# Moving the third score pass, the greater-of and its sums to other steps of an attention loop

### What is the reference?

```python
attn_exp   = softmax(causal(q @ k1.T * SCALE))
attn_noise = softmax(causal(q @ k2.T * SCALE))
attn  = attn_exp - sigmoid(lambda_logit) * attn_noise
denom = maximum(sum(abs(attn), -1), 1e-06)
out   = (attn / denom) @ v
x     = x + out.reshape(B, T, D) @ Wo.T
```

### What does the change do?

The third pass starts its units at steps 43 to 48 of a quad in place of 40, 41, 42, 44, 45, 46, and the greater-of, tied to it, follows two steps later as before. The sums of the greater go to steps 48, 50, 51 and 51, and stand in TensorE's step behind the second pass and ahead of the other sums, the third pass and the first pass. Their semaphore counts each of the four column blocks, and the first exponentials of a block wait for that block of the quad three before. The copy after the last quad comes two steps later with `USUM_AT[-1]`.

```diff
@@ -75,9 +75,9 @@
 TURN_MAX, SCORES_T, SUM_LAG = 13, 17, 2
 SUMS_DONE = SCORES_T + SLOTS - 1 + SUM_LAG
 COPY_SUMS, BACK, COEF, LOG, TURN_LOG = [SUMS_DONE + k for k in (1, 2, 3, 4, 7)]
-T_AT = [40, 41, 42, 44, 45, 46]
+T_AT = [43, 44, 45, 46, 47, 48]
 U_AT = [t + 2 for t in T_AT]
-USUM_AT = [45, 47, 48, 49]
+USUM_AT = [48, 50, 51, 51]
 LOAD_AHEAD = 6
 FINISH = 2 * SLOTS + BACK + 2
 
@@ -969,8 +969,7 @@
                     ins = pe.matmul(sums[32 * a:32 * (a + 1), j * P:SEQ], ones9[:, n // (NQ - 1), :],
                                     exps(0, n)[:, J_AT[j] + a * W:J_AT[j] + (a + 1) * W],
                                     start=n == NQ - 2 and j == 0, stop=n >= NQ - 2 and j == BPB - 1, skip_group_check=True)
-                if j == BPB - 1:
-                    ins.then_inc(usum_p, 1)
+                ins.then_inc(usum_p, 1)
 
             xo = obT
 
@@ -994,16 +993,17 @@
             def step_pe(pe, g):
                 if scores_at(g):
                     scores_t_pe(pe, *scores_at(g))
+
+                for j in range(BPB):
+                    n = quad_at(g, USUM_AT[j])
+                    if n is not None:
+                        usum_pe(pe, n, j)
                 if sums_at(g):
                     sums_pe(pe, *sums_at(g))
                 if scaled_at(g):
                     scaled_pe(pe, *scaled_at(g))
                 if g < NQ * SLOTS:
                     scores_pe(pe, g)
-                for j in range(BPB):
-                    n = quad_at(g, USUM_AT[j])
-                    if n is not None:
-                        usum_pe(pe, n, j)
                 n = quad_at(g, TURN_MAX)
                 if n is not None:
                     pe.wait_ge(mp_p, n + 1)
@@ -1059,8 +1059,8 @@
             def exp_act(a_, n, s):
                 w, items = SLOT[s]
                 j, W = BPB - w, w * P
-                if s == 0 and n >= E1_SLOTS:
-                    a_.wait_ge(usum_p, n - E1_SLOTS + 1)
+                if n >= E1_SLOTS and items[0] == (0, 0):
+                    a_.wait_ge(usum_p, BPB * (n - E1_SLOTS) + j + 1)
                 if s == 2 and n >= E2_SLOTS:
                     a_.wait_ge(sums_p, n - E2_SLOTS + 1)
                 st, h = items[0]
@@ -1114,7 +1114,7 @@
                     exp_act(a, *scores_at(g))
                 n = copied_at(g)
                 if n is not None:
-                    a.wait_ge(sums_p, n + 1) if n < LAST else a.wait_ge(usum_p, NQ)
+                    a.wait_ge(sums_p, n + 1) if n < LAST else a.wait_ge(usum_p, BPB * NQ)
                     if n >= 1:
                         done(a, "back", n - 1)
                     a.copy(oT[:], sums[:]).then_inc(oT_d, 1)
```

### What did one profiled run look like?

The page is one execution under the profiler, slowest core; times in us unless marked ns, Lnnn a source line. Parts: engine busy times, 40 slices in busy tenths (PEclk is TensorE's granted clock), DMA queues, the critical chain, the costliest instruction groups (busy, mean ns, idle before and its releaser), DMA issues.

```text
span 711.5 us, 13280 instructions
## 1 busy us (share of the span) xinstructions
PE 516.0 (73%) x4314; PEld 243.9 (34%) x4314; DVE 406.5 (57%) x817; ACT 359.8 (51%) x627; POOL 354.9 (50%) x586
## 2 busy tenths in 40 slices
PE   2429983159998878898887788888788875417992
PEld 1418881012332223233232222322222331217782
DVE  3542222066679858877867587788587445342232
ACT  1005451204675766775757557757558763104451
POOL 6633432304445557555665666545565658322342
PEclk9999995556999999999999799999789885557996
DMA  7635543432110031110022101101100003225664
GB/s 222 116 97 161 173 138 87 146 121 92 48 37 19 22 127 49 36 38 17 24 82 89 53 5 35 38 7 34 52 6 2 5 3 95 70 45 145 179 176 134
DMA packets 49988, 53.83 MB, mean 76 GB/s; under 512 B 8184, under 2 KB 35328, under 8 KB 49920
## 3 DMA queue, kind: packets, MB, share of 16 engines
q1 hardware_dynamic: 47168, 47.32, 23.2%
q0 software_dynamic: 2496, 5.13, 2.1%
q10 hardware_dynamic: 256, 0.53, 0.5%
HBM read 34.93 MB, written 18.71 MB: 75 GB/s over the span
## 4 chain that ended last, share of the span: by engine, by line
PE 43%; DVE 17%; POOL 13%; ACT 9%; DMA 7%; issue 7%; SPq 3%; POOLq 0%; ACTq 0%; DVEq 0%
DVE NM L1193 8%; PE sums L956 7%; PE pair L595 6%; PE pair L606 6%; DVE arena L1220 5%; PE pair L911 4%; PE sums L969 4%; PE pair L895 4%; PE pair L925 4%; ACT arena L1076 3%; POOL rows_by_expert L497 3%; POOL arena L1325 2%; POOL arena L1340 2%; DMA arena<-in_L_ffn_w_dram 2%; ACT arena L1085 2%
## 5 line engine op out<-in xcount | busy, mean ns | idle before, releaser
L1193 DVE TENSOR_REDUCE NM<-pair 128x2 f32<-128x1024 f32 (+3 forms) x176 | 196.3, 1123 | 121.4 <-PE pair L911 120.9
L1076 ACT ACTIVATE arena<-pair 128x1024 f32<-128x1024 f32 (+1 forms) x160 | 150.5, 943 | 46.1 <-PE pair L925 43.8
L1325 POOL TENSOR_SCALAR_AFFINE_SELECT arena<-arena 128x512 f32<-128x512 f32 x128 | 92.3, 729 | 105.8 <-ACT arena L1076 77.2
L1220 DVE TENSOR_TENSOR arena<-arena 128x1024 f32<-128x1024 f32 (+1 forms) x96 | 109.3, 1143 | 19.6 <-POOL arena L1340 19.6
L956 PE MATMUL sums<-arena,VE 128*32 128x128 f32 (+3 forms) x1024 | 101.7, 484 | 12.0 <-POOL arena L1325 9.1
L1085 ACT ACTIVATE arena<-pair 128x1024 f32<-128x1024 f32 (+1 forms) x96 | 84.9, 891 | 36.5 <-PE pair L939 32.6
L1340 POOL TENSOR_SCALAR_AFFINE_SELECT arena<-arena 128x256 f32<-128x256 f32 (+1 forms) x96 | 63.7, 664 | 56.4 <-ACT arena L1085 56.3
L658 POOL DMA_INDIRECT rows_by_token<-arena,home x46 | 43.9, 955 | 84.3 <-DVE arena L645 81.7
L911 PE MATMUL pair<-stack 48*128 48x128 bf16 (+3 forms) x512 | 70.5, 324 | 18.4 <-DMA stack<-stacks 18.4
L895 PE MATMUL pair<-maskb,identb 128*128 128x128 bf16 (+2 forms) x352 | 62.7, 263 | 24.4 <-DVE NM L1193 23.2
L925 PE MATMUL pair<-stack 54*128 54x128 bf16 (+3 forms) x512 | 68.7, 317 | 13.3 <-ACT arena L1076 7.5
(11 more groups left out here) (183 smaller groups left out, 569.8 us busy)
## 6 DMA issues: line engine op xcount, KB each, us to landing
arena<-in_L_ffn_w_dram SPq DMA_DIRECT2D x46, 256.0 KB, 2.7
stack<-stacks SPq DMA_DIRECT2D x96, 96.0 KB
stacks<-parts SPq DMA_DIRECT2D x12, 384.0 KB, 2.5
stacks<-parts SPq DMA_DIRECT2D x12, 256.0 KB, 2.7
arena<-rows_by_expert SPq DMA_DIRECT2D x46, 64.5 KB
arena<-rows_by_token SPq DMA_DIRECT2D x8, 256.0 KB, 3.8
stacks<-parts SPq DMA_DIRECT2D x12, 128.0 KB, 2.5
X<-in_L_attn_x_dram SPq DMA_DIRECT2D x4, 256.0 KB, 3.5
```

The source lines that it names most:

```text
L1076: a_.activation(of_pars(st, h, len(items)), o[:, :, 0:len(items) * W], ACT.Exp).then_inc(pair_a, 1)
L1193: v.tensor_reduce(NM[:, n % 2].rearrange("p (b g i) -> p b g i", b=2, i=BPB)[:, :, at:at + m, w - 1], pair[:, AT_PAIR["s", g] % 3, :, 0:m ...
L1220: v.tensor_tensor(e1, e1, e2c, ALU.max).then_inc(u_d, 1)
L1325: return pool.affine_select(out=e, in_=e, compare_op=ALU.is_ge, fill=0.0, base=0, pattern=[[0, 4], [1, P]], channel_multiplier=-1)
```

### How long did it take before?

| | before |
|---|---|
| runs, us | 724.94, 729.41, 714.94 |
| median, us | 724.94 |
| the profiled execution's own time, us | 713.3 |
| its span in the trace, us | 711.5 |
| mean granted TensorE clock | 0.864 |
| busy: TensorE, VectorE, ScalarE, GpSimd | 73%, 57%, 51%, 50% |

### Faster or slower?

Change in run time: +3.4%.

| | before | changed |
|---|---|---|
| median, us | 720.41 (5 runs, 714.94 to 729.41) | 746.38 (5 runs, 738.15 to 746.73) |
| ratio, 95% interval | | 1.0345 [1.0287, 1.0402]: slower |
| the profiled execution's own time, us | 713.3 | 738.15 |
| its span in the trace, us | 711.5 | 736.3 |
| mean granted TensorE clock of the span | 0.864 | 0.842 |

The profiled execution of the changed kernel is the fastest of its five (738.15 us), and that of the kernel before, 713.3 us, is faster than all five of its runs; the two spans lie 24.8 us apart, the medians 26.0. The ratios and their intervals are taken from executions in each kernel's faster state alone and are not exactly the quotients of the medians.

A forecast was written before the change was run, and what follows sets the result against it. In the attention loop no engine was taken as full; TensorE leads, and its 51 us of holes can be won. A quarter recovered, 13 us, less 5 us given back, nets 8 us less: 717 us, range 702 to 733.

The forecast's parts named there:

- ScalarE's and VectorE's crowded steps become flatter: Attention loop: ScalarE's steps 8 and 9 lose one 891 ns exponential; VectorE's 1143 ns greater-of leaves steps 9, 10 and 0.
- pair buffers come free earlier: Attention loop: flatter ScalarE and VectorE steps empty the three pair buffers sooner; part of the 13 us recovered.
- TensorE's 51 us of holes: TensorE's waits in 160 to 550 us: 23.4 before masks, 12.5 and 5.8 before score passes, 9.3 before sums; a quarter recovered.
- the copies as ScalarE's load: Loop steps 8 and 9: ScalarE's copies of the sums and back make these its fullest; they lose one exponential, 891 ns.
- VectorE's 2.3 us in steps 1 to 6: Attention loop: greater-of (1143 ns) spreads over steps 1 to 6, making each some 2.3 us of VectorE work.
- The 5 us given back for the sums of the greater: TensorE's loop steps: last greater-of one step before its sum, sum ahead of scores; loses 0.3 us in each of 16 rounds.
- whose bunching the prediction saw and put at nothing: TensorE's steps 4, 6 and 7: sums of the greater bunch there, making its steps less even; no time set for it.
- The prediction's strongest way to the other side: Loop: VectorE runs late, TensorE stands at the greater's sums, 1 us each round, 740 us; slower by over 2%: 0.16.
- two nearly empty steps: Kernel's tail: grows by two nearly empty steps, said to cost little; no size given.

### Why was the prediction wrong?

It forecast 717 us (702 to 733, with a chance of 0.16 for slower by over 2%); measured were 746.38 us, against 720.41 before, 1.0345 [1.0287, 1.0402].

**The main cause is the later steps, of the third pass and the greater-of first.** With the third pass alone put back to its old steps, and with it the greater-of two steps after, the kernel took 726.07 us, 20.3 less than changed. With the sums of the greater at their old steps too it took 708.43 us, 17.6 less again. What was left of the change then, the sums of the greater ahead in TensorE's step and the finer waits, made the kernel faster than before, 0.9824 [0.9747, 0.9901]. So the change holds a gain of 1.8% and two losses, of about 2.3% (1.0048 / 0.9824) and 3.0% (1.0345 / 1.0048). The sizes of the two losses hold for this order of putting back; the sums need what the greater-of makes, and the sums early with the pass late was not run.

**The step that failed** is the one that said ScalarE's and VectorE's crowded steps become flatter, "and pair buffers come free earlier", so that a quarter of TensorE's 51 us of holes, 13 us, is won. It counted each engine's work by step and took evenness for a gain. What matters is what each engine has to do while another one's result is on its way. In 160 to 550 us before and 160 to 570 us changed, TensorE's holes ahead of the masks, the second and third score pass and the sums came to 64.8 us, 13.8 more. With the third pass put back, TensorE's idle time in the loop fell from 76.7 to 64.0 us.

- ScalarE's part looks right by its row: TensorE's waits for it to empty a pair buffer fell from 7.5 to 2.7 us and from 5.8 to 4.7 us. But most of the first fall is a change of name. In two rounds in which ScalarE has the next batch's projection to do, TensorE stood still 2.67 us for a pair buffer before, and 3.5 to 3.6 us for ScalarE's copy of the sums after.
- The third pass in steps 7 to 9 was TensorE's work while ScalarE copied one quad's sums out of the single buffer that the next quad's sums need. Moved away, it left the wait bare: 1.5 us became 11.9 us in those windows, or 9.0 us became 14.6 us together with the waits for ScalarE's second-pass exponentials. With the copy ahead of ScalarE's exponential the changed kernel took 732.14 us, 14.2 less; the same order with the pass back brought nothing (728.35 us against 726.07 without it). The prediction saw the copies as ScalarE's load, not as a wait that the pass covered.
- VectorE's 2.3 us in steps 1 to 6 was sized rightly, but in steps 1 to 3 TensorE now has little to do (1.37 of 3.40 us in one such stretch, with VectorE busy throughout), since the change also took two of the sums of the greater out of them. TensorE meets VectorE's pace there: its wait ahead of the masks rose from 23.4 to 30.0 us, not down. With three of the sums of the greater one step earlier, so that one stands in step 3 again, the wait there fell from 8.9 us to nothing, but the wait ahead of the sums rose by 11.2 us. With the maximum ahead of the greater-of the time stayed at 746.47 us, and the wait moved to the sums of the greater, 6.1 to 24.4 us.
- The 5 us given back for the sums of the greater were put on the wrong thing. That the last greater-of has one step before its sum was so before the change too (steps 48 and 49, now 50 and 51). The order ahead, with the finer waits, gained 12 us, and the later steps of these sums, whose bunching the prediction saw and put at nothing, cost 17.6 us with the pass at its old steps. In the changed kernel the wait that the 5 us named went from 4.9 to 6.1 us over the span.
- The prediction's strongest way to the other side came to 740 us, near what was measured: VectorE runs late in six successive steps, and TensorE stands still at the sums of the greater with scores ready behind them. The first half is seen in the wait ahead of the masks; the second is only those 1.2 us more, so the nearness of the number is in part luck.
- Nothing was set down for TensorE's clock. Over the loop the granted clock went from 0.90 to 0.86, with 117.9 us at the lower level, 1.2 GHz, for 77.8. Both kernels show the clock fall right after two waits for VectorE of about 1 us each in succession (1.10 and 1.01 us before, 1.20 and 0.93 us changed). The Trainium skill, "TensorE: Matmul & The Clock Gate", section "A second HAM failure mode: psum-queue depth-cycling", tells of another kernel in which TensorE often stands idle briefly between groups of matmuls, the clock swings between its two levels, and throughput suffers. This trace agrees in kind, by those waits. The sum of idle time does not fix the clock here: with the maximum first, 82.9 us of idle time in the loop went with 0.89, and 76.7 us in the changed kernel with 0.86.
- The tail was called two nearly empty steps. Behind the last maximum the changed kernel took 3.7 us more (169.3 for 165.6). But with the old steps and only the order ahead it took 169.5 us there, so the two steps are not shown to be the reason.

Open: how the 20 us of the moved pass divide between the wait for the copy, VectorE's pace and the clock. The copy ahead took off 14 us, and sums of the greater one step earlier (47, 49 and 50) took off 11 us (735.69 us), but the two were not run together, and in the trace of the first only 2.4 us of the loop's 11.3 us gain are idle time, 8.8 us matmuls that ran shorter at a clock of 0.89 for 0.86. The order ahead and the finer waits were not run apart; in the trace of the two alone TensorE's idle time in the loop is no shorter (60.6 us for 58.8), and the matmuls ran 9.0 us shorter.

### What carries over to other kernels?

Before moving work out of a crowded step, look what wait of another engine that work covers; here two units of a pass hid the copy of a single accumulator, and once they were gone 14 us depended on whether ScalarE did that copy or an exponential first. Put the steps of two engines side by side rather than evening out each by itself: here a sum of the greater placed ahead of the masks took away the wait for VectorE at that step (10.6 to 0.3 us at one, 8.9 us to nothing at another), though a part came back ahead of the sums. When a wait has gone from one row of a profile, look whether it stands in another one under a new name: here 2.67 us for a pair buffer became 3.5 us for a copy. A change of several parts should be measured part by part, since here a gain of 1.8% was buried under losses of 2.3% and 3.0%.

### What was not expected of the hardware?

A shorter wait went with more gain in running time than in waiting: with the copy ahead, TensorE's idle time in the loop fell by 2.4 us, while the 2998 matmuls recorded in either took 334.27 us in place of 343.10, with 93.5 us at the lower clock for 117.9. That the clock is the reason was not tested. Less time at the lower clock was not enough by itself: with VectorE's maximum first, the lower clock lasted 93.6 us and the kernel was no faster (746.47 us).
